# A small vision transformer's expert layer: the experts' weights spread by rows through device memory instead of by matmuls

**Profiler page.** One profiled execution on the slowest core, in us unless ns is written; L12 is line 12 of the kernel. 1 busy time (PEld: TensorE's weight loads), 2 busy tenths in 40 slices (PEclk: granted clock), 3 DMA queues, 4 the chain that ended last, 5 costly groups with the idle time before them and its releaser, 6 DMA issues.

```text
span 160.6 us, 5770 instructions
## 1 busy us (share of the span) xinstructions
PE 144.8 (90%) x2366; PEld 116.3 (72%) x2366; DVE 110.5 (69%) x306; ACT 87.2 (54%) x205; POOL 68.5 (43%) x146
## 2 busy tenths in 40 slices
PE   7799999989998868999999999999978789999981
PEld 7488878888467555876878788878867558777741
DVE  4423588887872895997988857765487876677651
ACT  3251844207459685787686775572256335554621
POOL 6876029226574639494672861120000003333420
PEclk9999999959999999999999999999999999999999
DMA  3921021999200000000000000000000000000001
GB/s 116 300 69 42 15 52 26 201 205 219 42 0 0 4 4 0 4 4 0 4 4 4 6 4 0 4 6 4 0 4 0 0 0 2 4 0 0 0 4 35
DMA packets 10221, 5.58 MB, mean 35 GB/s; under 512 B 5138, under 2 KB 9234, under 8 KB 10196
## 3 DMA queue, kind: packets, MB, share of 16 engines
q1 hardware_dynamic: 10144, 5.21, 14.3%
q10 hardware_dynamic: 52, 0.01, 0.0%
HBM read 5.08 MB, written 0.14 MB: 32 GB/s over the span
## 4 chain that ended last, share of the span: by engine, by line
PE 59%; DVE 21%; ACT 11%; issue 4%; DMA 2%; POOL 1%; DVEq 0%; ACTq 0%; POOLq 0%
PE bank L1304 51%; PE bank L1311 5%; DVE umax L1131 3%; PE bank L1308 2%; DMA region<-in_x_dram 2%; DVE smax L1075 2%; ACT etx L396 2%; ACT L405 2%; DVE usum L1144 2%; ACT region L565 1%; DVE stats L974 1%; ACT fe L589 1%; DVE sexp L1081 1%; DVE region L1227 1%; DVE ssum L1086 1%
## 5 line engine op out<-in xcount | busy, mean ns | idle before, releaser
L859 POOL TENSOR_TENSOR total<-total,fe 128x272 f32<-128x272 f32 x12 | 9.3, 771 | 39.0 <-DVE fe L1280 39.0
L675 ACT ACTIVATE region<-bank 128x272 f32<-128x272 f32 x32 | 12.4, 403 | 10.6 <-PE bank L1304 10.6
L1227 DVE TENSOR_TENSOR region<-region,bank 128x272 f32<-128x272 f32 x32 | 13.5, 437 | 4.1 <-ACT region L675 2.5
L830 POOL TENSOR_TENSOR etx<-etx,urec 128x272 f32<-128x272 f32 x16 | 10.4, 653 | 10.5 <-DVE urec L1146 10.5
L565 ACT ACTIVATE region<-bank,imgmask 128x512 f32<-128x512 f32 (+1 forms) x17 | 11.4, 684 | 3.7 <-PE bank L1304 3.7
L1144 DVE TENSOR_REDUCE usum<-fe 128x8 f32<-128x512 f32 x16 | 10.8, 676 | 3.6 <-ACT fe L589 3.1
L1131 DVE TENSOR_REDUCE umax<-bank 128x8 fp32r<-128x512 f32 x16 | 10.7, 666 | 3.3 <-PE bank L1304 3.1
L1304 PEld LDWEIGHTS bank<-sn,region 64*64 64x64 f32 x512 | 9.6, 134 | 4.2 <-issue 2.6
L1304 PE MATMUL bank<-sn,region 64*64 64x64 f32 x512 | 11.7, 224 | 0.5 <-ACT fe L589 0.3
L396 ACT ACTIVATE region<-bank 128x272 f32<-128x272 f32 (+1 forms) x19 | 8.3, 434 | 6.6 <-PE bank L1311 4.3
L820 POOL TENSOR_TENSOR sw<-sexp,srec 128x512 f32<-128x512 f32 x6 | 6.3, 1044 | 11.6 <-DVE srec L1088 11.6
(11 more groups left out here) (280 smaller groups left out, 382.5 us busy)
## 6 DMA issues: line engine op xcount, KB each, us to landing
w<-in_L_ffn_w_dram SPq DMA_DIRECT2D x5, 512.0 KB, 9.0
region<-in_x_dram SPq DMA_DIRECT2D x6, 256.0 KB, 4.3
region<-in_L_tok_W_dram SPq DMA_DIRECT2D x1, 192.0 KB, 3.4
wfx_a<-in_L_ffn_W_fx_dram SPq DMA_DIRECT2D x1, 128.0 KB
wx_a<-in_L_ffn_W_x_dram SPq DMA_DIRECT2D x1, 128.0 KB
wout<-in_L_ffn_W_out_dram SPq DMA_DIRECT2D x1, 128.0 KB, 2.3
out_dram<-xn SPq DMA_DIRECT2D x2, 64.0 KB, 1.7
wv<-in_L_ffn_W_v_dram SPq DMA_DIRECT2D x2, 16.0 KB
```

Of the source, the lines that this page charges most:

```text
L675: nc.scalar.activation(silu[:, n % SILUS, :], bank[2 * n % RING][:, 0:HALF], ACT.Silu).then_inc(s["e_silu"], 1)
L830: nc.gpsimd.tensor_tensor(mine, mine, urec[:, t % 2, p, :].unsqueeze(2).unsqueeze(3).to_broadcast([128, H, 2, N]), ALU.mult).then_inc(s["u ...
L859: nc.gpsimd.tensor_tensor(mine, mine, share[:, d % SHARES, :], ALU.add).then_inc(s["e_acc"], 1)
L1227: nc.vector.tensor_tensor(hid[:, n % HIDS, :], silu[:, n % SILUS, :], bank[(2 * n + 1) % RING][:, 0:HALF], ALU.mult).then_inc(s["e_hid"], 1)
```

**Old kernel.**

| | before |
|---|---|
| time, median of 3 executions | 162.32 us (162.19 to 165.32) |
| the profiled execution: time, span | 162.37 us, 160.6 us |
| mean granted clock of TensorE | 0.989 |
| busy: TensorE | 144.8 us, 90% of the span |
| busy: VectorE, ScalarE, GpSimd | 110.5, 87.2, 68.5 us (69%, 54%, 43%) |
| chain that ended last | TensorE 59%, VectorE 21%, ScalarE 11%, issue 4%, DMA 2% |
| GB/s moved, highest slices of 40 | 300 at the start, 201 to 219 while the experts' weights load |

**Reference program.**

```python
logits = jnp.einsum('bsd,de->bse', x, gate_w) + gate_b
probs = jax.nn.softmax(logits, axis=-1)
top_probs, top_idx = jax.lax.top_k(probs, 2)
top_probs = top_probs / jnp.sum(top_probs, axis=-1, keepdims=True)
dispatch = jnp.sum(jax.nn.one_hot(top_idx, n_experts, dtype=x.dtype) * top_probs[..., None], axis=-2)
h1 = jnp.einsum('bsd,edh->bseh', x, w1)
h2 = jnp.einsum('bsd,edh->bseh', x, w2)
hidden = jax.nn.silu(h1) * h2
expert_out = jnp.einsum('bseh,eho->bseo', hidden, w3)
return jnp.einsum('bseo,bse->bso', expert_out, dispatch)
...
h = h + _L1_ffn_ref(_layernorm(h, axis=-1), ...)
```

**Patch.** The weights' rows (16 experts by 544 tokens) are turned by TensorE as before, but with 16 columns in place of 64. ScalarE and VectorE halve them into `gateT`, the sync queue stores that to device memory, and 8 transfers bring it back, each with the rows of two experts, every row repeated over 64 partitions. They land in memory that earlier stages no longer use (`t1`, `etx`). The spreading matmuls are gone. The weightings of pairs 0 to 5 stand in the fifth to the eighth pair. The first five pairs' down-projections still pass through ScalarE; those of the last three are weighted straight out of PSUM. The gate's matmuls stand behind the first unit, and four of its VectorE steps stand ahead of the first hidden products. The splits of the weights into high and low parts and the constants for them fall away. `rest_turned(6)` stands ahead of `split_rest`.

```diff
+        gateT = sb("gateT", [E, T])
+        gate_rows = nc.dram_tensor("gate_rows", [E, T], F32, kind="Internal").ap()
...
+        GATED = 1
+        GROUP_OF = (0, 0, 1, 1, 1, 2, 2, 2)
+        WEIGHTED = {4: ((), (0, 1)), 5: ((2, 3, 4), (5, 6)), 6: ((7, 8), (9,)), 7: ((10, 11), ())}
+        def wide(j):
+            return t1[:, j, :] if j < HH else etx[:, :, :, :, :].rearrange("p s h a n -> p (s h a n)")[:, (j - HH) * T:(j - HH + 1) * T]
...
+            sp.wait_ge(s["d_sb"], 2)
+            sp.dma_start(gate_rows, gateT[:, :]).then_inc(s["d_sb"], 16)
+            sp.wait_ge(s["d_sb"], 2 + 16)
+            for j in range(PAIRS):
+                sp.dma_start(wide(j), gate_rows[2 * j:2 * j + 2, :].unsqueeze(1).to_broadcast([2, D, T])).then_inc(s[f"wide{GROUP_OF[j]}"], 16)
...
-            for j in (PAIRS - 2, PAIRS - 1):
-                for i in range(2):
-                    keep_product(j, i)
+                    if j == GATED + 1 and u == 0:
+                        act.wait_ge(s["d_ps"], 1)
+                        nc.scalar.activation(gateT[:, 0:NT // 2 * R], bank[5][0:E, 0:NT // 2 * R], ACT.Copy, scale=0.5).then_inc(s["d_sb"], 1)
...
             dve.wait_ge(s["ln_ps"], 6)
+            rest_turned(6)
             split_rest()
-            rest_turned(6)
...
-            hidden(0)
-            hidden(1)
             dve.wait_ge(s["g_ps"], 1)
             step(nc.vector.tensor_reduce(gmax[:, :], gps, AX_X, ALU.max))
...
             step(nc.vector.tensor_reduce(gr[:, :], gc[:, :, :], AX_X, ALU.max))
-            hidden(2)
+            hidden(0)
+            hidden(1)
...
-            step(nc.vector.tensor_copy(gsplit[:, :, 0:E], gw[:, :, :]))
-            nc.vector.tensor_tensor(gsplit[:, :, LOW:LOW + E], gw[:, :, :], gsplit[:, :, 0:E].bitcast(F32), ALU.subtract).then_inc(s["g_disp"], 1)
+            hidden(5)
+            nc.vector.tensor_tensor(gw[:, :, :], gc[:, :, :], gs1[:, :, :], ALU.add).then_inc(s["g_disp"], 1)
...
             def weighted(d):
-                dve.wait_ge(s["e_y"], d + 1)
-                dve.wait_ge(s["db_ps"], d + 1)
+                j, i = divmod(d, 2)
+                dve.wait_ge(s[f"wide{GROUP_OF[j]}"], 16 * wide_loads(GROUP_OF[j]))
+                if j < PRODUCTS:
+                    dve.wait_ge(s["e_y"], d + 1)
+                    values = product[:, d, :]
+                else:
+                    dve.wait_ge(s["e_down"], d + 1)
+                    values = bank[6 + i][:, 0:HALF]
                 if d >= SHARES:
                     dve.wait_ge(s["e_acc"], d - SHARES + 1)
-                nc.vector.tensor_tensor(share[:, d % SHARES, :], product[:, d % (2 * PRODUCTS), :], bank[spread_bank(d)][:, 0:HALF], ALU.mult).then_inc(s["e_w"], 1)
+                nc.vector.tensor_tensor(share[:, d % SHARES, :], values, wide(j)[:, i * HALF:(i + 1) * HALF], ALU.mult).then_inc(s["e_w"], 1)
...
                     if j >= 1:
-                        pe.wait_ge(s["e_y"], 2 * (j - 1) + i + 1)
+                        pe.wait_ge(s["e_y"] if j - 1 < PRODUCTS else s["e_w"], 2 * (j - 1) + i + 1)
...
-            def dispatch(d):
...
-                mm_(bank[spread_bank(d)][:, 0:HALF], sel[:, 2 * j:2 * j + 2, :].rearrange("p e d -> p (e d)"),
-                    dispT[:, i * HALF:(i + 1) * HALF]).then_inc(s["db_ps"], 1)
...
                         up(n)
-                    if j == 0 and place == 0:
-                        gate()
+                        if n == 0:
+                            gate()
```

More of the change, by code:

```diff
@@ L44, in vit_tower_kernel @@
     assert D == SL and S == 64 and B * HP == P and HW <= SL and B == 2 * GH * (NT - 1) + 2 and HID == P and C == 3
-    LOW = 32
     NORM_FILL = (4, 8, 6, 6)
@@ L138, in vit_tower_kernel @@
         rev = sb("rev", [P, E])
-        pick = sb("pick", [128, E])
-        sel = sb("sel", [128, E, D], F32R)
         twin = sb("twin", [128, D])
@@ L228, in vit_tower_kernel @@
         gth = sb("gth", [P, NT])
-        gsplit = sb("gsplit", [P, NT, D], F32R)
-        dispT = sb("dispT", [128, T], F32R)
+        gateT = sb("gateT", [E, T])
+        gate_rows = nc.dram_tensor("gate_rows", [E, T], F32, kind="Internal").ap()
         total = sb("total", [128, TP])
@@ L253, in vit_tower_kernel @@
             warm tokwT_ps tokwT_sb re_even re_odd pix_ps pix_even pix_odd tok_ps h_upd
-            wT_ps wT_sb ab_ps ab_sb pick gram_ps gram_even gram_odd ws_ps ws_sb rt wvo_ps wvo_sb vo_ps vo_hi vo_sb l1_ps l1_sb
+            wT_ps wT_sb ab_ps ab_sb gram_ps gram_even gram_odd ws_ps ws_sb rt wvo_ps wvo_sb vo_ps vo_hi vo_sb l1_ps l1_sb
             ln_st ln_mv ln_cen ln_std ln_rstd ln_xn ln_ps ln_xT
@@ L260, in vit_tower_kernel @@
             t_ps t_sb
-            w_hi w_lo x_hi x_hi_last x_lo g_ps g_sub g_exp g_step g_disp d_zero sel d_ps d_sb e1_ps e2_ps db_ps e_silu e_hid e_down e_y e_w e_acc e_fin h_turned h_sum
+            w_hi w_lo x_hi x_hi_last x_lo g_ps g_sub g_exp g_step g_disp wide0 wide1 wide2 twin d_ps d_sb e1_ps e2_ps e_silu e_hid e_down e_y e_w e_acc e_fin h_turned h_sum
             e_turn e_act e_dve stored""".split()
@@ L322, in col, with weighted_at, wide_loads @@
             return v.rearrange("(n a) -> n a", a=1)
[L325 to L334, removed]
+        GATED = 1
+        GROUP_OF = (0, 0, 1, 1, 1, 2, 2, 2)
+        WEIGHTED = {4: ((), (0, 1)), 5: ((2, 3, 4), (5, 6)), 6: ((7, 8), (9,)), 7: ((10, 11), ())}
+        assert len(GROUP_OF) == PAIRS
+        def weighted_at(j, place):
+            return WEIGHTED[j][place] if j in WEIGHTED else ()
+        def wide(j):
+            return t1[:, j, :] if j < HH else etx[:, :, :, :, :].rearrange("p s h a n -> p (s h a n)")[:, (j - HH) * T:(j - HH + 1) * T]
+        def wide_loads(group):
+            return GROUP_OF.count(group)
         xv = x.rearrange("b c (hp i) w -> c b hp (i w)", hp=HP)
@@ L678, in keep_product @@
                 act.wait_ge(s["e_down"], 2 * j + i + 1)
-                if j >= PRODUCTS:
-                    act.wait_ge(s["e_w"], 2 * (j - PRODUCTS) + i + 1)
-                evac(product[:, 2 * (j % PRODUCTS) + i, :], bank[6 + i][:, 0:HALF]).then_inc(s["e_y"], 1)
+                evac(product[:, 2 * j + i, :], bank[6 + i][:, 0:HALF]).then_inc(s["e_y"], 1)
             for j in range(PAIRS):
[L684 to L687, removed]
                 for u in range(UNITS):
@@ L692, in _ @@
                         nc.scalar.activation(gth[:, :], gr2[:, :], ACT.Tanh, scale=0.5).then_inc(s["g_exp"], 1)
-                    if j >= 2 and u < 2:
+                    if 2 <= j < PRODUCTS + 2 and u < 2:
                         keep_product(j - 2, u)
-            for j in (PAIRS - 2, PAIRS - 1):
-                for i in range(2):
-                    keep_product(j, i)
+                    if j == GATED + 1 and u == 0:
+                        act.wait_ge(s["d_ps"], 1)
+                        nc.scalar.activation(gateT[:, 0:NT // 2 * R], bank[5][0:E, 0:NT // 2 * R], ACT.Copy, scale=0.5).then_inc(s["d_sb"], 1)
             act.wait_ge(s["e_fin"], 1)
@@ L771, in masked_values @@
                                             imgmask[:, :].unsqueeze(2).to_broadcast([P, GH, D]), ALU.mult)
-            pool.wait_ge(s["pick"], 2)
-            nc.gpsimd.tensor_copy(sel[:, :, :], pick[:, :].unsqueeze(2).to_broadcast([128, E, D])).then_inc(s["sel"], 1)
-            nc.gpsimd.tensor_tensor(twin[:, :], ident[:, 0:D], ident[:, D:2 * D], ALU.add).then_inc(s["sel"], 1)
+            nc.gpsimd.tensor_tensor(twin[:, :], ident[:, 0:D], ident[:, D:2 * D], ALU.add).then_inc(s["twin"], 1)
             pool.wait_ge(s["v_sb"], 1)
@@ L868, in _ @@
             dve.wait_ge(s["ident"], 2)
-            nc.vector.tensor_tensor(pick[:, :], ident[:, 0:E], ident[:, LOW:LOW + E], ALU.add).then_inc(s["pick"], 1)
-            dve.wait_ge(s["pick"], 1)
-            nc.vector.tensor_scalar(pick[:, :], pick[:, :], 0.5, None, ALU.mult).then_inc(s["pick"], 1)
             nc.vector.tensor_scalar(negid[:, :], ident[:, :], -1.0, None, ALU.mult).then_inc(s["negid"], 1)
[L873 to L876, removed]
             for k in range(0, NCH, 2):
@@ L1254, in _ @@
             step(nc.vector.tensor_tensor(gs2[:, :, :], gd2[:, :, :], over(gr2), ALU.is_equal))
-            hidden(3)
+            hidden(2)
             step(nc.vector.tensor_tensor(gc[:, :, :], gs2[:, :, :], ranks, ALU.mult))
             step(nc.vector.tensor_reduce(gr[:, :], gc[:, :, :], AX_X, ALU.max))
-            hidden(4)
+            hidden(3)
             step(nc.vector.tensor_tensor(gs2[:, :, :], gc[:, :, :], over(gr), ALU.is_equal))
             step(nc.vector.tensor_tensor(gc[:, :, :], gs2[:, :, :], gs1[:, :, :], ALU.subtract))
-            hidden(5)
+            hidden(4)
             step(nc.vector.tensor_tensor(gs1[:, :, :], gs2[:, :, :], gs1[:, :, :], ALU.add))
@@ L1264, in _ @@
             step(nc.vector.tensor_tensor(gc[:, :, :], gc[:, :, :], over(gth), ALU.mult))
-            hidden(6)
```

(39 more changed lines are left out.)

**Effect.** Run time went up by 19.1%.

The kernel takes 193.06 us where it took 162.31: a ratio of 1.1915, 95% interval 1.1837 to 1.1994, 19% slower; the ratio is taken without one slow execution before, of 165.32 us. The profiled execution took 193.03 us, with a span of 191.3 us and a mean granted clock of 0.893. The first matmul of the expert stage stands at 121.86 us (121.05 before), so all but 0.8 us of the loss lies behind it.

A forecast was written before the change was run, and what follows sets the result against it. TensorE was taken to set the expert stage's pace, with a relay tail behind it. Gate -0.7, spreading matmuls -1.4, VectorE +0.3 and tail -1.3 us sum to -3.1: 159.1 us, between 157.7 and 161.4.

The forecast's parts named there:

- the transfers: Expert stage: eight stores of weight rows, 278 KB each, at some 205 GB/s, all done near 146 us, no cost.
- The way to the other side: Spread reads at half rate: VectorE holds hidden products, TensorE stops 4 us or more, about 164 us; slower chance 0.07.
- The gate: Turning matmuls in the expert stage: an earlier gate start and two fewer VectorE steps remove TensorE's wait, -0.7 us.
- The spreading matmuls: Expert stage's steady stretch: eleven spreading matmuls fall away, -1.4 us; VectorE's extra work in the sixth pair, +0.3 us.
- The tail: End of expert stage: last pairs skip ScalarE, TensorE no longer waits to spread, final sums follow each other, -1.3 us.

**Why the prediction was wrong.**

The prediction was 159.1 us, between 157.7 and 161.4 (162.3 less its 3.1 is 159.2); the kernel took 193.06.

**The step that failed: the transfers.** The eight transfers bring the weights' rows back from device memory, each row repeated over 64 partitions. The prediction gave them the rate of the experts' load, some 205 GB/s, and had all rows in place near 146 us, at no cost. They ran at 51 GB/s, 5.4 us for 272 KB, and the last of them were usable at 181.63 us; VectorE waited 29.8 us for rows, and the span grew by 30.7. This is the main cause. The rate went with the source's outermost count: each transfer reads 2 rows, each repeated 64 times inside, and with a count of 2 the DMA share was 0.13 at 51 GB/s, with 4 it was 0.26 at 102 GB/s (170.49 us), and with 64 the rate was 170 to 212 GB/s and the kernel took 161.04 us with the same bytes from the same rows. The runs with 4 and with 64 both made 16 transfers of one row each in place of 8 of two rows, so the split alone is not the cause. With 64, the last transfer was issued at 143.8 us and took 3.1 us to land, so the rows were in place near 147 us: at that rate the forecast plan held. With 128 different rows read in the slow shape it was 51 GB/s and 192.29 us, so repeated reading is not the cause either. The Trainium skill's page "DMA: Bandwidth & Descriptors", in "Rules for kernel authors", says the same of the shape: a transfer with an outermost dimension of size c below 16, a leading broadcast for instance, is confined to at most c engines. The trace agrees: 0.13 is 2 of 16, and 0.26 is 4 of 16. The experts' loads, from which the rate was borrowed, have 64 or 128 rows outermost.

**The way to the other side** was named with its mechanism, slow spread reads and VectorE held in order, but sized at half the rate and 164 us; the measured rate was a quarter, and this way got a chance of 0.07. With the copies written as 4 by 16 the rate was that half, 102 GB/s, and the kernel took 170.49 us. So even the size for that case was short: two groups of rows were late, and VectorE's waits of 4.15 and 5.46 us for them add up.

**The gate** was forecast to give 0.7 us, by starting it earlier. TensorE's idle time of 0.74 us at the matmuls that turn the gate's weights is gone, and they begin 0.75 us sooner behind the stage's first matmul (8.74 us against 9.49). The size held, in part by luck: TensorE now waits 0.51 and 0.60 us for the first hidden products, which the forecast had only as a limit, and a wait of 0.76 us for ScalarE went away, which it did not name.

**The spreading matmuls** were to give 1.4 us by falling away, less 0.3 because VectorE gets more to do in one pair of experts. With each row in a transfer of its own and its 64 copies outermost (161.04 us), the stretch from the turning matmuls to the second last down-projection took 21.04 us (129.74 to 150.78) against 20.63 before (130.54 to 151.17): 0.4 us longer, not 1.1 shorter. The step priced a weighting like a hidden product, 437 ns. The nine operations that VectorE has in the sixth pair of experts (four hidden products, five weightings), put at 3.5 us (nine times 437 ns is 3.9), took 4.57 us (141.28 to 145.85), 0.26 of it a wait for rows. The new weighting takes both factors from SBUF, where the old one had one in PSUM. Beside a GpSimd add, which reads SBUF too, it lasts up to 1045 ns; with the adds left out, at most 443 ns, the nine operations took 3.82 us (144.04 to 147.86, 0.48 of it a wait for rows), and the stretch took 20.17 us (132.36 to 152.53). That is 0.5 us shorter than before, not 1.1; what the rest went to is not shown, though VectorE waited 1.24 us for rows in that execution. These are rows of the run with the adds, VectorE first, then GpSimd (an add beside each of the long ones):

```profile
146.55 1.03 DVE L1273 TENSOR_TENSOR fe<-region,t 128x272 f32<-128x272 f32 x1
147.50 0.43 DVE L1273 TENSOR_TENSOR fe<-region,etx 128x272 f32<-128x272 f32 x1
...
148.55 1.03 DVE L1273 TENSOR_TENSOR fe<-region,etx 128x272 f32<-128x272 f32 x1
...
150.21 0.78 DVE L1273 TENSOR_TENSOR fe<-bank,etx 128x272 f32<-128x272 f32 x2
```

```profile
145.66 1.62 POOL L857 TENSOR_TENSOR total<-total,fe 128x272 f32<-128x272 f32 x2 [0.38 <-DVE fe L1273]
147.66 1.62 POOL L857 TENSOR_TENSOR total<-total,fe 128x272 f32<-128x272 f32 x2 [0.38 <-DVE fe L1273]
...
150.71 1.48 POOL L857 TENSOR_TENSOR total<-total,fe 128x272 f32<-128x272 f32 x2 [0.28 <-DVE fe L1273]
```

The weighting at 146.55 ends at 147.58, just behind the adds that end at 147.28. The later ones that read PSUM (`bank`) stay at 0.43 us with adds beside them. In the Trainium skill's page "SBUF — State Buffer", under "Who interferes with whom", a VectorE instruction with two SBUF inputs contends with a GpSimd instruction that reads SBUF, and one with at most one SBUF input, outside the 2-port modes, does not. The trace agrees on both, with 1.03 us and 0.43.

**The tail** was forecast at 1.3 us less. With the 64 copies outermost it ran 3.92 us from the second last down-projection to the end of the sums (150.78 to 154.70), against 5.64 before (151.17 to 156.81): 1.7 us less. Right in kind, 0.4 us too small.

With the copies outermost the stage gave -0.75 + 0.41 - 1.72 = -2.1 us of the forecast -3.1, by one profiled execution of each kernel; over whole executions the ratio to the kernel before was 0.9917. Its 161.04 us lie within the predicted range, but partly by luck: one term came out near its size, one with the wrong sign, and the tail gave more than forecast.

**What to carry to other kernels.**

Price a transfer by its own access patterns on both sides, not by the rate of another transfer: when a broadcast stands inside a small outermost count, issue it so that the copies stand outermost. When a fix moves an operand from PSUM to SBUF, look at what GpSimd does beside it: the instruction's duration in the old trace no longer prices it. And an engine that works in order turns one late operand into a stall of everything behind it, so see how late each group may come before the stage is built on it.

**What was not expected of the hardware.**

TensorE's granted clock fell once its waits for the rows had begun, and that cost something when the last rows were there. Between 150 and 170 us, where it was busy for 8.3 of 20 us, the granted clock was 0.50, the 1.2 GHz level; ahead of the first wait, between 136 and 140 us, it was busy throughout at 1.00, the 2.4 GHz level. After the last rows the last two down-projections (x16) took 3.88 us with the clock at 0.50. With the copies outermost they took 2.5 us (150.78 to 153.31, x8 twice) with the clock at 1.00. First the kernel after, with the clock of that stretch third from the end of the second row, then the run with the copies outermost:

```profile
182.22 3.88 PE L1294 MATMUL bank<-region,w 128*64 128x272 f32 x16 [8.25 <-DVE fe L1272]
```

```profile
182.20:185.90 3.70, 3.68 (x16) 1.76 (x18) 2.23 (x6) 0.00 (x0) 1.43 (x2) 0.50 0.00 0
```

```profile
150.78 1.14 PE L1295 MATMUL bank<-region,w 128*64 128x272 f32 x8
152.17 1.14 PE L1295 MATMUL bank<-region,w 128*64 128x272 f32 x8 [0.25 <-DVE fe L1273]
```

The sync queue was held as well: of the 8 slow transfers the first two occupied it for 0.57 and 0.51 us, the third to the seventh for 4.79 to 5.30 us each, and the last for 3.66. With the copies outermost an issue took 0.68 us on average.
